# The second group's projections as 64-row products on the two row halves of the array

**Profiler page.** The page is one execution under the profiler, slowest core; times in us unless marked ns, Lnnn a source line. Parts: engine busy times, 40 slices in busy tenths (PEclk is TensorE's granted clock), DMA queues, the critical chain, the costliest instruction groups (busy, mean ns, idle before and its releaser), DMA issues.

```text
span 101.4 us, 1985 instructions; the slowest of 8 cores (100.1 to 101.4 us)
## 1 busy us (share of the span) xinstructions
PE 95.3 (94%) x666; PEld 77.5 (76%) x666; DVE 43.5 (43%) x98; ACT 42.5 (42%) x80; POOL 14.9 (15%) x43
## 2 busy tenths in 40 slices
PE   5999999999999999999999999999999999999910
PEld 5978888888888988888888898888888855856800
DVE  1063799045544981037300168223650067506470
ACT  2542253688766202227222430222742242855750
POOL 3000002000001409100000002800000003713720
PEclk9999999999999999999999999999999999999995
DMA  0598999698946400110020000020001300234263
GB/s 4 174 254 271 332 321 300 229 290 252 350 149 244 183 0 0 40 65 6 2 85 19 0 6 0 2 80 23 0 0 29 82 0 0 98 112 157 95 240 135
DMA packets 7930, 11.74 MB, mean 116 GB/s; under 512 B 1904, under 2 KB 2672, under 8 KB 7920
## 3 DMA queue, kind: packets, MB, share of 16 engines
q1 hardware_dynamic: 7488, 11.23, 35.1%
q10 hardware_dynamic: 432, 0.39, 1.2%
HBM read 9.50 MB, written 2.11 MB: 115 GB/s over the span
## 4 chain that ended last, share of the span: by engine, by line
PE 94%; DVE 1%; POOLq 1%; issue 1%; DVEq 0%
PE ring L462 22%; PE ring L380 22%; PE ring L363 11%; PE ring L399 9%; PE gram L514 8%; PE gram L380 5%; PE gram L374 4%; PE aux L380 3%; PE spare_bank L380 3%; PE ring L428 3%; PE ring L487 1%; PE gram L487 1%; PE gram L370 1%; PE gram L475 1%; PE aux L487 1%; PE aux L502 1%
## 5 line engine op out<-in xcount | busy, mean ns | idle before, releaser
L561 ACT ACTIVATE zT<-ring 128x512 f32<-128x512 f32 x12 | 7.2, 598 | 17.7 <-PE ring L380 15.5
L462 PE MATMUL ring<-w_hi,hT_hi 128*128 128x512 f32 (+1 forms) x36 | 13.4, 372 | 0.0
L462 PE MATMUL ring<-w_lo,hT_hi 128*128 128x512 f32 (+1 forms) x36 | 13.2, 366 | 0.0
L462 PE MATMUL ring<-w_hi,hT_lo 128*128 128x512 f32 (+1 forms) x36 | 13.2, 365 | 0.0
L380 PE MATMUL ring<-hT_hi,w_hi 128*128 128x512 f32 x32 | 12.6, 392 | 0.0
L725 DVE TENSOR_TENSOR w_lo<-stage,w_hi 128x512 fp32r<-128x512 f32 x16 | 10.7, 704 | 4.3 <-ACT w_hi L553 4.3
L380 PE MATMUL ring<-hT_hi,w_lo 128*128 128x512 f32 x32 | 12.5, 389 | 0.0
L380 PE MATMUL ring<-hT_lo,w_hi 128*128 128x512 f32 x32 | 12.5, 389 | 0.0
L462 PEld LDWEIGHTS ring<-w_hi,hT_hi 128*128 128x128 f32 x36 | 6.8, 188 | 2.7 <-issue 1.6
L721 DVE TENSOR_TENSOR w_lo<-ring,w_hi 128x512 fp32r<-128x512 f32 x4 | 2.8, 692 | 14.1 <-ACT w_hi L561 14.1
L561 ACT ACTIVATE stage<-ring 128x512 f32<-128x512 f32 (+1 forms) x8 | 4.5, 568 | 8.7 <-PE ring L462 8.7
(11 more groups left out here) (132 smaller groups left out, 160.8 us busy)
## 6 DMA issues: line engine op xcount, KB each, us to landing
stage<-x SPq DMA_DIRECT2D x2, 1024.0 KB, 10.2
stage<-xT SPq DMA_DIRECT2D x7, 256.0 KB, 9.6
out<-stage SPq DMA_DIRECT2D x7, 256.0 KB, 2.3
stage<-wT_grav SPq DMA_DIRECT2D x4, 256.0 KB, 8.8
stage<-w_v SPq DMA_DIRECT2D x4, 256.0 KB, 5.4
stage<-wT_o SPq DMA_DIRECT2D x4, 256.0 KB, 7.8
stage<-wT_lang SPq DMA_DIRECT2D x3, 256.0 KB, 8.3
spread<-cols_dram SPq DMA_DIRECT2D x4, 128.0 KB, 2.8
```

The source lines that it names most:

```text
L462: last = pe.matmul(bank(name), a[g][:, c, tile], b[:, c, cols_], start=(c == 0 and n == 0), stop=(c == DC - 1 and n == 2))
L561: act.activation(dst, bank(name), ACT.Copy).then_inc(hi_written, 1)
```

**Timings so far.**

| | before |
|---|---|
| median of 3 runs (lowest to highest) | 102.8 us (102.65 to 102.99) |
| span of the profiled execution, slowest core | 101.4 us |
| spans of the 8 cores | 100.1 to 101.4 us |
| mean granted TensorE clock of a core, of full speed | 0.986 to 0.999 |
| PE busy in 28 to 58 us | all of it |
| PE in the chain that ended last | 94% of the span |
| ScalarE busy | 42.5 us (42%) |
| VectorE busy | 43.5 us (43%) |
| PE's waits in the whole program | 1.1 us at the start, 0.2 us once |

**Task.**

```python
z_l = einsum('bnd,ed->bne', h, W_lang)          # the projections of this change
z_g = einsum('bnd,ed->bne', h, W_grav)
v   = einsum('bnd,ed->bne', h, W_V)
zn  = z_l / maximum(norm(z_l), EPS)
A_l = maximum(zn @ zn^T, 0) * not_eye           # per graph, 64x64
d2  = maximum(sq + sq^T - 2 * z_g @ z_g^T, 0)   # sq = sum(z_g * z_g)
A_g = exp(-d2 / (2 * sigma^2)) * not_eye
K   = w_l * row_normalised(A_l * adj) + (1 - w_l) * row_normalised(A_g * adj)
y   = layernorm(x + (K @ v) @ W_O^T)
```

**Modification.** The 8 jobs of group 1 are made in two blocks of four (LANG, then GRAV). A block has four phases of 24 products. Each product takes 64 rows of the array instead of 128; products alternate between the lower and the upper row half, and the two halves write to two different banks. Phase 0 has the lower half's depth of job 0 and the upper half's of job 1, phase 1 those of jobs 2 and 3, phase 2 the lower half's of job 1 and the upper half's of job 0, phase 3 those of jobs 3 and 2. So jobs 0 and 1 are complete after phase 2, and jobs 2 and 3 after phase 3. The copy of a job of group 1 waits until both jobs of its pair are complete. grams(0) stands behind phase 0 of LANG, where it stood behind job 0. ScalarE's program order is the same.

```diff
+        half_filled = sem("half_filled")
...
+            def z_phase(w, phase):
+
+                g = GROUPS - 1
+                low, high = ((0, 1), (2, 3), (1, 0), (3, 2))[phase]
+                if phase < 2:
+                    take(("z", g, w, low))
+                    take(("z", g, w, high))
+                else:
+                    pe.wait_ge(half_filled, (w * 2 + phase - 1) * 2)
+                operands = ((w_hi, hT_hi), (w_hi, hT_lo), (w_lo, hT_hi))
+                for c in range(DC):
+                    if phase == 0:
+                        pe.wait_ge(w_lo_ready[w], c + 1)
+                        pe.wait_ge(h_lo_ready[g], c + 1)
+                    for n, (a, b) in enumerate(operands):
+                        for half, j in enumerate((low, high)):
+                            depth = slice(half * N, (half + 1) * N)
+                            last = pe.matmul(bank(("z", g, w, j)), a[w][depth, c, j * P:(j + 1) * P], b[g][depth, c, :],
+                                             start=(phase < 2 and c == 0 and n == 0),
+                                             stop=(phase > 1 and c == DC - 1 and n == 2))
+                            if c == DC - 1 and n == 2:
+                                last.then_inc(half_filled if phase < 2 else ring_filled, 1)
...
-            z_job(1, LANG, 0)
+            z_phase(LANG, 0)
             grams(0)
-            for j in range(1, DC):
-                z_job(1, LANG, j)
-            for j in range(DC):
-                z_job(1, GRAV, j)
+            for phase in range(1, DC):
+                z_phase(LANG, phase)
+            for phase in range(DC):
+                z_phase(GRAV, phase)
             c_job(0)
             grams(1)
...
             def z_part(g, w, j):
+                if g > 0:
+                    act.wait_ge(ring_filled, JOB["z", g, w, j | 1] + 1)
                 hi(("z", g, w, j), zT[g][w][:, j, :])
```

**Forecast.** The prediction took PE to bound the kernel, with no wait on it between 28 and 58 us. It summed 102.8 + 2.6 (late order) + 0.9 (clock) = 106.3 us, range 104.8 to 108.4.

**Effect.** Change in run time: +5.6%.

The kernel became slower: 108.92 us after, 102.99 us before on the same chip, a ratio of 1.0559 with a 95% interval of 1.0537 to 1.0581, so about 5.8 us.

A forecast was written before the change was run, and what follows sets the result against it.

The forecast's parts named there:

- the first copy 9.2 us later: ScalarE's first copy of group 1 moves from 31.30 to the end of LANG's phase 2, 9.2 us later.
- exps(0) at 54.8: On ScalarE, exps(0) moves from 45.59 to about 54.8 and ends at 56.2, behind a chain without slack.
- the bank free at 56.8: The copy of (1, GRAV, 0), whose bank c_job(0) needs, comes only after exps(0) and is done at 56.8.
- way to the other side: ScalarE's late chain 3 us or more shorter, no c_job(0) wait: 101.9 us; chance of faster by over 0.3%: 0.04.
- 102.8: Starting time in us of the forecast's sum, to which 2.6 and 0.9 were added.
- Net: 2.6 us later: c_job(0) on PE starts 2.6 us later because of ScalarE's order, and what follows on PE moves with it.
- 0.9 as the likely size: Clock falls on some core after the wait; c_job(0) at half rate costs 0.5 to 1.5 us, likely 0.9.
- If pairs of row halves do as well, 96 pairs save about 1.1 us: Group 1's products on PE: spacing 3 ns over streaming time, as for small output products, would save about 1.1 us.
- about 3 us: PE's wait ahead of c_job(0), which would be ready at 53.3 to 53.8 but needs the bank.
- two more changes give back 0.2: On PE, two more changes of the array's shape cost 0.2 us of the saving from pairs.
- a gain of 0.9: PE's rate: about 1.1 us saved by pairs, with 0.2 given back by changes of the array's shape.
- 1 to 3 us: How long c_job(0) would run at half rate if the clock falls, costing 0.5 to 1.5 us more.

**Why the prediction was right in its direction and too small.**

**The main cause.** ScalarE works through a fixed program order. The change completes jobs in pairs, so that the first copy of group 1 can start only at 40.39 us instead of 31.30 (slowest core of each kernel). Behind that copy stood three chunks of W_O, behind these VectorE's whole chain for group 0's attention with a trip through DRAM in it, behind that chain its exponentials on ScalarE (exps(0)), and behind these the copy that frees the bank for c_job(0), the product that follows the projections on PE. PE stood still for 3.4 us ahead of c_job(0) and then ran most of it at half clock. Moving the W_O chunks and two small exponentials ahead of that first copy, with nothing else changed, brought the kernel from 108.92 to 103.54 us, where it took 102.99 before the change. Holding the copies back in the kernel before, with its old 128-row products, made it 109.35 us, 1.0537 times the kernel before, against 1.0559 for the change.

**Foretold and found.** The prediction named this chain and followed it: the first copy 9.2 us later, exps(0) at 54.8, the bank free at 56.8, c_job(0) 2.6 us later, and possibly a fall of the clock. After the change it took, from the first product of group 1 to c_job(0), 56.24 - 27.43 = 28.8 us on a core where the trip through DRAM was as short as before, and 54.19 - 28.33 = 25.9 before, so 2.9 us more. Slower was right, and so was the path; 106.3 us was forecast, with a range up to 108.4, and 108.92 measured. The prediction's way to the other side, a chain shorter by 3 us or more, didn't come.

**The steps that failed** are the sizes of both terms that the prediction added to 102.8. "Net: 2.6 us later" measured 4.6 on the core that ended last: 58.10 - 27.63 = 30.5 us from the first product of group 1 to c_job(0), where it took 25.9 before. "0.9 as the likely size" for the clock measured 1.6. The 2.0 us that the first term lacks come from two premises, the trip through DRAM (1.7 us) and the rate with the changes of shape (0.6), less 0.3 by which the rest of the chain was shorter than reckoned.

**The trip through DRAM was taken as fixed.** From squared_norms(0) to distances(0) it took 8.5 us on the core that the prediction read. After the change it took 10.2 us on core 4, the slowest (45.15 to 55.34), and 8.5 us on core 1. The part that grew can be named: the sync engine (SPq, its queue) issued the two broadcasts back from DRAM as promptly on both cores, first row core 1, second row core 4.

```profile
49.94 1.08 SPq L252 DMA_DIRECT2D spread<-cols_dram  x2
50.13 1.10 SPq L252 DMA_DIRECT2D spread<-cols_dram  x2
```

But distances(0) began at 53.46 on core 1 and at 55.34 on core 4, 3.5 and 5.2 us after these issues. The median from issue to landing was 2.9 and 3.9 us. With ScalarE's order put right it was the write ahead of them that took longer, 2.3 to 2.9 us on the eight cores instead of 1.4; VectorE's wait on the slowest core was 7.79 us, and cost nothing, since there the chain has slack. Why a transfer takes longer is open; no run isolates it.

**"If pairs of row halves do as well, 96 pairs save about 1.1 us": they saved nothing.** Pairs of 64-row products followed each other at 0.227 us, as full products did. The prediction carried a spacing of 3 ns over the bare streaming time from fp32 products on quarters of the array to fp32r products on halves; it didn't carry. With the change of the array's shape, the missing gain brought the first copy 12.8 us after the first product of group 1 (40.39 - 27.63), where 12.1 were reckoned. It also made PE ready later than reckoned, as did a wait of about 0.65 us for a bank ahead of GRAV's first phase, which the prediction didn't have; so the wait of "about 3 us" was only 1.67 us on core 1.

The bare 512 columns take 213 ns at 2.4 GHz, and about 13 ns come on top of each product. The excess is the same for products with 256 columns, in the timeline of PE after the change:

```profile
100.67 0.28 PE L486 MATMUL ring<-w_lo,hT_hi 128*128 128x256 f32 x1
100.79 0.28 PE L486 MATMUL ring<-w_hi,hT_lo 128*128 128x256 f32 x1
```

They are 0.120 us apart, 256 columns at 2.4 GHz are 0.107: 13 ns again. Half the rows and two banks at once did not hide them. At 1.2 GHz they are not there: the products of c_job(0) on core 4 followed each other at (61.90 - 58.91) / 7 = 0.427 us, which is 512 columns at that clock and no more. What they are, the change of weights or something else, no run here tells apart. The Trainium skill's page "TensorE: Matmul & The Clock Gate", Back-to-back issue gap, gives columns / 2.4 + 2.5 ns for the warm gap of isolated products, by which 512 columns would be 216 ns, and about 131 ns for a sustained stream of weight loads and products of 512 columns. The rows here, which are such a stream, say 227, and they decide.

**The change of the array's shape was mis-sized**: "two more changes give back 0.2" measured 0.48 us, 0.24 each, as the step is followed by slower spacing of the next products. With the gain gone and this, rate and shape together are a loss of 0.5 us where a gain of 0.9 was forecast. In the changed kernel only the part ahead of the first copy reaches the end; what PE lost behind that, its wait ahead of c_job(0) took up.

**The clock was mis-sized**: "0.9 as the likely size" measured 1.6 us on each of the four cores that it hit: from the start of c_job(0) to the next products it took 4.5 us there, and 2.9 on the four cores without the fall. On the slowest it was low for 3.4 us, over the "1 to 3 us" allowed for, and eight of c_job(0)'s twelve products began 0.43 us apart. As the metric takes the slowest of 8 cores, the full cost counts, not a mean over cores. With the copies held back in the kernel before, it cost 1.3 to 2.5 us on seven cores.

The sum for the slowest core, against the core that was slowest before: 4.6 us more up to c_job(0), 1.7 us more for c_job(0) itself, 0.1 us behind it, less 0.7 us by which this core happened to begin the stretch earlier: 5.7 us, as 107.1 - 101.4. Of the 1.7 us 1.6 are the clock's. The other 0.1 belongs to the start behind the wait: without any 64-row product, with the copies held back, c_job(0) took 2.94 us behind a wait with no fall of the clock, against 2.81.

**What to carry to other kernels.**

Work that another engine's fixed program order has put behind a copy moves with that copy. Before making results complete in pairs or blocks, list what stands behind the first copy in the copying engine's order, follow it to what it feeds, and move ahead whatever doesn't need the copy. And a rate is to be taken from a row of the same type and shape; a wait of 2 us on a busy TensorE is to be priced with the clock behind it, and a trip through DRAM in a chain with its longest duration, both on the slowest core.

**What the runs showed of the hardware.**

- Two 64-row fp32r products side by side on the array's row halves, in two banks, take as long as one 128-row product: 0.227 us for 512 columns. The pairing itself costs nothing and brings nothing.
- Going from 128-row products to 64-row products, and back, cost 0.24 us each time: 0.09 at the step and 0.15 in the products behind it.
- A product of 128 rows at 2.4 GHz took 13 ns more than its columns, at 512 columns (227 ns) and at 256 (120 ns); at 1.2 GHz 512 columns took 427 ns, nothing more than the columns.
- After the change the clock fell on a core that had waited 1.82 us and stayed on one that had waited 1.77 us; with the copies held back in the kernel before, with its 128-row products, it stayed on a core that had waited 2.61 us and fell on one that had waited 2.62 us. So the length of the wait alone does not settle it. Where it fell, c_job(0) took 1.6 us more after the change and 1.3 to 2.5 us more with the copies held back; 12 products in the wait kept it at 2.4 GHz on every core.
- The same small trip through DRAM (4 KB out, twice 128 KB back) held VectorE for 6.3 to 7.2 us on seven cores and 8.05 us on one, in the same execution. There the broadcasts back took longer (a median of 3.9 us from issue to landing instead of 2.9); with ScalarE's order put right the write out did, 2.3 to 2.9 us instead of 1.4.
